# Statistics of a later batch moved ahead of the softmax division in the segment attention stage

## What was changed

In turn j VectorE's statistics of batch j+3 go ahead of add_to_x(j-1) and of the softmax sums (normalise(j), normalise_global(j)). GpSimd's deviations of batch j+3 go ahead of shift_x(j+1) and place(j). ScalarE normalises batch j+3 in turn j, where it normalised batch j+2.

```diff
--- before.py
+++ after.py
@@ -1394,14 +1394,13 @@
                     if 0 <= j < B:
                         shift(j)
                         shift_global(j)
+                    if j + 3 < B:
+                        statistics(j + 3)
                     if j >= 1:
                         add_to_x(j - 1)
                     if 0 <= j < B:
                         normalise(j)
                         normalise_global(j)
-
-                    if j + 3 < B:
-                        statistics(j + 3)
                 dve.wait_ge(s.x_added, B)
 
             @block.gpsimd
@@ -1437,12 +1436,12 @@
                 deviations(0)
                 deviations(1)
                 for j in range(-1, B):
+                    if j + 3 < B:
+                        deviations(j + 3)
                     if j + 1 < B:
                         shift_x(j + 1)
                     if j >= 0:
                         place(j)
-                    if j + 3 < B:
-                        deviations(j + 3)
                 pool.wait_ge(s.p_ready, ST * B)
 
             @block.scalar
@@ -1498,8 +1497,8 @@
                         exp(j)
                     if j + 1 < B:
                         copy_projected(j + 1)
-                    if 2 <= j + 2 < B:
-                        normalise(j + 2)
+                    if j + 3 < B:
+                        normalise(j + 3)
         clear(nc, rest.sems + s)
```

## The computation

```python
x = x + _L0_attn_ref(_layernorm(x, axis=-1), ...)

def _layernorm(x, axis=-1, eps=1e-05):
    m = jnp.mean(x, axis=axis, keepdims=True)
    v = jnp.var(x, axis=axis, keepdims=True)
    return (x - m) / jnp.sqrt(v + eps)

# _L0_attn_ref, SEG = 32
scores = jnp.einsum('bnse,bnte->bnst', Q, K) * SCALE      # inside each segment of 32 rows
attn = jax.nn.softmax(scores, axis=-1)
local = jnp.einsum('bnst,bnte->bnse', attn, V)
summ = xs[:, :, 0, :]                                     # first row of each segment
Qg = jnp.einsum('bnd,ed->bne', summ, wq) + bq             # Kg, Vg alike
sg = jnp.einsum('bne,bme->bnm', Qg, Kg) * SCALE
ag = jax.nn.softmax(sg, axis=-1)
gout = jnp.einsum('bnm,bme->bne', ag, Vg)
fused = local + gout[:, :, None, :]
out = jnp.einsum('bld,ed->ble', fused.reshape(B, L, D), wc) + bc
```

## Where the time went without the edit

| | |
|---|---|
| median of 3 runs | 2801.83 us (2795.71 to 2813.69) |
| the profiled execution | 2795.71 us, its span 2793.8 us |
| granted TensorE clock, mean | 0.923 of full speed |
| the changed stage | about 171 to 262 us of the span |
| granted clock at 171 to 198, 198 to 243, 243 to 262 us | 0.64, 1.00, 0.92 |
| busy in the 45 us from 198 to 243 us | PE 40.89, VectorE 38.64, ScalarE 24.51, GpSimd 23.03 us |

### Its profile

How to read it: one execution, slowest core, us unless ns; L and a number is a source line. 1 busy time by engine, 2 the same in 40 slices (tenths; PEclk the granted TensorE clock), 3 DMA queues, 4 the chain that set the end, 5 groups by cost and what they waited for, 6 DMA issues and landing times. The chain is left out here.

```text
span 2793.8 us, 44541 instructions
## 1 busy us (share of the span) xinstructions
PE 2319.4 (83%) x13383; PEld 1181.2 (42%) x13383; DVE 2035.9 (73%) x5815; ACT 1844.7 (66%) x4697; POOL 933.7 (33%) x1259
## 2 busy tenths in 40 slices
PE   3868768378888876799999999997858888888888
PEld 3446445212222244344444444445324444444453
DVE  4547637699989857576666666665688999999866
ACT  2234224357777754577777777775559999999965
POOL 2544353635435245200000000004734444444337
PEclk9788687689999976999999999999979999999999
DMA  6421320032322200000000000000011111110001
GB/s 178 122 79 61 109 88 9 17 71 52 80 52 52 52 1 32 1 1 1 1 1 1 1 1 1 1 1 1 1 36 31 31 31 31 31 31 16 16 1 31
DMA packets 227629, 94.65 MB, mean 34 GB/s; under 512 B 175746, under 2 KB 215490, under 8 KB 227394
## 3 DMA queue, kind: packets, MB, share of 16 engines
q1 hardware_dynamic: 218560, 82.61, 12.4%
q0 software_dynamic: 3584, 7.58, 0.9%
q10 hardware_dynamic: 5250, 1.62, 0.3%
HBM read 30.66 MB, written 19.17 MB: 18 GB/s over the span
## 5 line engine op out<-in xcount | busy, mean ns | idle before, releaser
L2564 ACT ACTIVATE s_pT<-s_ps_t 128x512 f32<-128x512 f32 x1024 | 626.5, 639 | 140.5 <-PE s_ps_t L2152 123.9
L2312 DVE TENSOR_REDUCE s_neg_max<-s_ps_a 128x1 f32<-128x512 f32 x1024 | 666.1, 682 | 63.2 <-PE s_ps_a L2118 53.2
L2555 ACT ACTIVATE s_first<-s_ps_a,s_neg_max 128x512 f32<-128x512 f32 x512 | 391.6, 765 | 24.5 <-DVE s_neg_max L2312 23.0
L2164 PE MATMUL s_ps_t<-ident,s_first 128*128 128x128 f32 x2048 | 316.5, 285 | 82.4 <-ACT s_pT L2564 69.9
L2896 DVE CUSTOM_DVE_ANT_0 s_e<-s_ps_a,w_alibi 128x128 f32<-128x128 f32 (+3 forms) x512 | 231.0, 489 | 187.6 <-PE s_ps_a L2741 187.4
L2483 POOL TENSOR_SCALAR s_first<-s_first,s_rec 128x512 f32<-128x512 f32 x128 | 232.2, 1814 | 367.5 <-DVE s_rec L2318 361.5
L3012 ACT ACTIVATE s_e<-s_e,s_neg_max 128x128 f32<-128x128 f32 (+3 forms) x512 | 282.9, 555 | 41.5 <-DVE s_neg_max L2896 40.0
L2118 PE MATMUL s_ps_a<-s_lanesT 64*128 64x512 bf16 x1024 | 275.5, 401 | 38.5 <-DMA s_lanesT<-n_lanes 21.7
L2164 PEld LDWEIGHTS s_ps_t<-ident,s_first 128*128 128x128 f32 x2048 | 221.0, 142 | 181.9 <-ACT s_pT L2564 139.8
L2182 PE MATMUL s_ps_o<-s_pT,n_v_pad 128*32 128x512 f32 x2048 | 277.7, 616 | 12.3 <-ACT s_oT L2570 12.3
L3022 ACT ACTIVATE s_pT<-s_ps_t 128x512 f32<-128x512 f32 (+3 forms) x512 | 196.1, 434 | 123.8 <-PE s_ps_t L2753 123.3
(11 more groups left out here) (423 smaller groups left out, 4054.0 us busy)
## 6 DMA issues: line engine op xcount, KB each, us to landing
s_y_rows<-s_zeros SPq DMA_DIRECT2D x4, 2048.0 KB, 10.6
s_parts<-s_y_rows SPq DMA_DIRECT2D x32, 256.0 KB, 4.0
s_token_rows<-s_rows SPq DMA_DIRECT2D x2, 2176.0 KB, 9.9
s_Wi<-L_ffn_experts_inter SPq DMA_DIRECT2D x2, 1792.0 KB, 15.3
x<-L_attn_x SPq DMA_DIRECT2D x4, 512.0 KB, 8.1
out<-x SPq DMA_DIRECT2D x8, 256.0 KB, 2.3
s_lanesT<-n_lanes SPq DMA_TRANSPOSE x64, 4.6
s_shiftedT<-n_lanes SPq DMA_TRANSPOSE x64, 2.4
```

What stands on the lines that cost most here:

```text
L2164: last = pe.transpose(st[n % NK][:, t * P:(t + 1) * P], first[:, p % NF, 2 * t + a, i * P:(i + 1) * P], G.ident[:])
L2312: dve.tensor_reduce(neg_max[:, column(n):column(n) + 1], sa[n % NA][:], AX.X, ALU.max, negate=True).then_inc(s.max_ready, 1)
L2555: act.activation(first[:, g % NF, n % PU, :], sa[n % NA][:], ACT.Exp, bias=neg_max[:, n:n + 1], accum_out=sum1[:, n % (NR * PU):n % (NR * ...
L2564: act.activation(pT[:, n % NP, :], st[n % NK][:], ACT.Exp).then_inc(s.probs_ready, 1)
```

## Measured

Run time went up by 0.74%.

The changed kernel takes 2820.99 us (median of 19 runs, 2811.18 to 2833.19), the kernel before, run in turn with it, 2799.0 us (19 runs, 2781.72 to 2813.69). The ratio is 1.0074, with a 95% interval of 1.0056 to 1.0092: slower by 0.7%, or 16 to 26 us.

What follows compares the result with a forecast made beforehand. Bound by a ring of dependences, not one full engine: a turn becomes 9.17 + 2.93 + 1.2 - 0.92 = 12.4 us, and five turns add 5 x 3.2 = 16 us to 2802. Forecast 2818 us, 2804 to 2832 in 8 cases of 10.

Steps and rivals of the forecast that it cites:

- the ring: Segment attention stage: GpSimd placing, TensorE products and scores, VectorE softmax, placing again; 9.17 us a turn with statistics, 8.24 without.
- the block of statistics: VectorE, between the scores and the softmax sums, where it has no slack: adds the whole 2.93 us to a turn.
- the faster placing: GpSimd's placing without statistics beside it: 1.32 us in place of 2.24 us, taking 0.92 us off a turn.
- GpSimd's delay: Deviations (1.74 us) and shift_x (1.27 us) ahead of the placing, against VectorE's own 1.82 us: about 1.2 us more a turn.
- 12.4 us for a turn: Placing to placing in a turn with statistics: 9.17 + 2.93 + 1.2 - 0.92 = 12.4 us.
- the 16 us for five of them: Five turns with statistics (j = 0 to 4), each longer by 3.2 us: 16 us on 2802 us.
- ScalarE's earlier normalising: ScalarE's normalising moved to an earlier turn: claimed to shorten nothing on the ring.
- a few microseconds: TensorE idles longer in each turn with statistics; if its granted clock falls there, this comes on top.
- The counter-case: Block and deviations find room in the ring's waits; only the faster placing is left, 5 x 0.92 = 4.6 us saved, 2797 us.

## Looking back

### Why the prediction was right, and what it undersized

The kernel became slower by 22 us (2799.0 to 2821.0 us in 19 runs each, ratio 1.0074, interval 1.0056 to 1.0092). The main cause is that the change takes VectorE's statistics of a later batch (2.93 us), which ran beside GpSimd's placing and cost 0.92 us a turn there, and puts them onto the ring that paces the segment attention stage: GpSimd places the softmax blocks of a batch, TensorE multiplies values by them and then makes the scores of the next batch, VectorE makes their softmax, and GpSimd places again. With TensorE's clock held up by dummy matmuls in its waits, the turn from placing to placing took 12.5 us in place of 9.17 us wherever it holds statistics, and 11.1 us when GpSimd's list was put back as well; before, a turn without statistics took 8.24 us.

The 26.1 us by which the stage grew in the profiled execution split in three, each taken from two traces that differ in that part and in the number of dummy matmuls. The dummy matmuls lengthened no turn: those at the full clock took 11.10 us with and without them with GpSimd's list as before, and 12.51 and 12.52 us with it changed.

- 10.8 us is VectorE's own part. With GpSimd's list put back to the order before and the clock held, the stage took 103.65 us against 92.87 us. Of the 10.8 us, 0.9 us lie behind the last placing (7.22 against 6.28 us), where the output matmuls of the last batch ran at the low clock and before at the full one; the other 9.8 us answer to 5 x (2.93 - 0.92) = 10.05 us.
- 6.6 us is GpSimd's part. With GpSimd's list changed as well and the clock held, the stage took 110.25 us. Its turns took 12.5 in place of 11.1 us, since the deviations and shift_x stand ahead of the placing. Behind the last placing this execution had the full clock again, 1.0 us less, so the part itself is 7.6 us; the forecast had 5 x 1.2 = 6 us.
- 8.8 us is TensorE's clock. The change as it is took 119.01 us against the 110.25 us with dummy matmuls; products and scores took 2.08 us each in most turns where they took 1.16 us. The figure is of one execution each and depends on where the clock changed: the one with dummy matmuls came 0.7 us later to its first placing (29.21 against 28.50 us from the start of the stage), and it was already that much behind ahead of its first added dummy matmul, after a first projection that ran longer at the low clock. The medians of the whole kernel do not show this part: the ratio to before is 1.0074 (1.0056 to 1.0092) without the dummy matmuls and 1.0071 (1.0029 to 1.0113) with them.

Point by point:

- The prediction held that the stage is paced by a ring of dependences and not by a full engine. Right: six kernels with the same work, but for some dummy matmuls, had turns with statistics of 9.2 to 17.2 us, by the order of the lists and the clock that followed.
- It put the block of statistics at 2.93 us on VectorE without slack there. Right in place and size: with VectorE's list alone changed, full-clock turns took 11.1 us, against 9.17 + 2.93 - 0.92 = 11.2 us.
- It put the faster placing at 0.92 us. Right: 1.31 to 1.33 us in each of the five kernels in which no statistics run beside it, against 2.24 us.
- It put GpSimd's delay at 1.2 us in a turn. Nearly right: 12.5 less 11.1 us is 1.4 us. The forecast of 12.4 us for a turn came out at 12.5 us, and the 16 us for five of them at 17.4 us of stage time with the clock held.
- It forecast that ScalarE's earlier normalising shortens nothing. Right: with it and without it a full-clock turn took 11.1 us.
- It priced the clock at "a few microseconds" and left it out of the 2818 us. This is the term that was sized too small: about 2 us for a turn at the low clock, 8.8 us in the profiled execution, a third of what the stage lost. What it did not see is a wait in which TensorE idles in mid-turn: VectorE's addition of a finished batch to x now stands behind the statistics, and the value projection of the next batch waits up to 2.16 us for the PSUM buffer that this addition reads. The wait is not itself on the ring, for the products behind it still start on the end of the placing (0.27 us of idle time before them). In the changed kernel the products took 2.08 us after each of the three waits of 2.16 us, and 1.16 us after the one of 1.09 us; as the dummy matmuls filled TensorE's other waits too, no run shows that this one alone lowers the clock.
- The counter-case, 2797 us by the faster placing alone, assumed that the block would find room in waits of the ring. No turn with the block ahead of the softmax came below 11.09 us in any kernel, so there was none.

The whole time came out 3 us from the 2818 us forecast, and part of that closeness is luck. The start of the sum was 2802 us, the median of three runs, and 19 runs gave 2799 us, so the forecast was a step of 16 us against 22 us measured; the high start and the small step offset each other in part. Whole times also carry what later stages do that the change does not touch: from the tenth stage to the end, profiled executions took 846.9 to 848.8 us or 859.7 to 860.7 us (848.7 us before, 859.7 us with the change). How much the clock costs in the median execution was not measured, as each kernel was profiled once.

### What to carry to other kernels

Where a stage is paced by a ring through several engines, ask of every block that you move not how busy its engine is but whether it stands inside the ring or in the shadow of another engine's step. A block of 2.93 us that slows its neighbour by 0.92 us by running beside it is cheap where it is; in series it costs the whole 2.93 us. And if a move on one engine makes another wait in order, as the deviations did here, that engine's whole list behind it waits too; count TensorE's new idle time as well, because the clock may fall with it.

### What the runs showed of the hardware

The placing was slowed by its neighbour in a particular way: of the 32 copies the shortest took 279 ns and the longest 832 ns, and in the kernel before the placing that started at 223.51 us overlapped two additions on VectorE (at 223.85 and 224.56 us, the rows of the experts stage added to x) that each read two operands from SBUF. Its first two copies took 1.17 us together. After the change no copy took over 293 ns. The Trainium skill (SBUF — State Buffer, Who interferes with whom) states that a VectorE instruction with two SBUF inputs contends with a GpSimd instruction that reads SBUF; the trace agrees with that, though no run here took the two additions away by themselves. VectorE was slowed beside GpSimd too: the small scaling of the global probabilities (16x16) that started at 213.06 us in the changed kernel took 1.08 us while GpSimd added the bias to x, and 0.22 us in all eight batches before; TensorE's turn of these probabilities waits for it. No run isolates the cause of that.

The clock did not fall in every turn under the same order of work: with VectorE's list alone changed, products of about 2.08 and 1.16 us alternate from turn to turn. TensorE's wait ahead of the value projection alternates with them: 1.27 and 1.44 us ahead of the products of 1.16 us, 2.16 and 2.15 us ahead of the long ones. A turn at the low clock brings TensorE later to that wait, and so shortens it, which would explain the alternation; no run tests this. With dummy matmuls in the idle stretches this ended: the turns of each of the two kernels that had them agree within 0.03 us (12.49 to 12.52 us, and 11.09 to 11.10 us).
